# Router with stationary weights in four column groups, turned by a VectorE block transpose

### What does this kernel compute?

```python
x = x + attention(layernorm(x), Wq, bq, Wk, bk, Wv, bv, Wo)   # 16 heads
xn = layernorm(x)
scores = (einsum('btd,ed->bte', xn, router_w) + router_b) / max(temperature, 0.1)   # 8 experts
gates = sinkhorn(scores, iters=3)          # over the experts, then over the tokens of a batch
topk_vals, topk_idx = top_k(gates, 2)
ffn = xn + sum over the two experts of (relu(xn @ wg[e]) * (xn @ wp[e])) @ wo[e] * gate
out = x + ffn     # gate: topk_vals over their sum
```

### What does the change do?

The router's product is turned around: its weights, padded from 8 to 32 columns and cleared once, are the stationary side, and the tokens move. Column group j takes the tokens 32j to 32j+31 of each of the four 128-token tiles and writes partitions 32j to 32j+31, 128 columns. VectorE then transposes each 32x32 block from PSUM into `logits`, one unit after the matmuls, and scales them from there one unit later. The router has one unit, 10, instead of 10 and 11.

```diff
-    ("router", 0, "dve", "routed", (10, 11)),
+    ("router", 0, "dve", "routed", (10,)),
...
-        rwT = sb("rwT", [P, KT, NE], F32)
+        rwT = sb("rwT", [P, KT, 32], F32)
+        logits = sb("logits", [P, TT, 32], F32)
...
                 elif name == "router":
-                    if piece == 0:
-                        for k in range(KT):
-                            wait_emptied(pe, ("xn_cols", k, b))
-                    for t in range(2 * piece, 2 * piece + 2):
-                        for k in range(KT):
-                            last = mm(o[:, t * NE:(t + 1) * NE], xnc[:, k, t * P:(t + 1) * P], rwT[:, k, :],
-                                      k == 0, k == KT - 1)
+                    for k in range(KT):
+                        wait_emptied(pe, ("xn_cols", k, b))
+                    for k in range(KT):
+                        blocks = xnc[:, k, :].rearrange("p (t j r) -> p j t r", t=TT, j=4)
+                        for j in range(4):
+                            last = mm(o[32 * j:32 * j + 32, 0:P].rearrange("p (t r) -> p t r", t=TT), rwT[:, k, :],
+                                      blocks[:, j, :, :], k == 0, k == KT - 1)
...
             act.wait_ge(w_turned, 13)
-            copy(rwT[:, :, :], s1[:, 0, 0:KT * NE].rearrange("p (k n) -> p k n", k=KT)).then_inc(w_copied, 1)
+            act.wait_ge(rw_cleared, 1)
+            copy(rwT[:, :, 0:NE], s1[:, 0, 0:KT * NE].rearrange("p (k n) -> p k n", k=KT)).then_inc(w_copied, 1)
...
                 elif name == "router":
-                    n = routed_in(b - 2)
-                    first, _, _, half = group_of(n)
-                    t0 = (b - 2 - first) * TT
-                    last = nc.vector.scalar_tensor_tensor(
-                        out=sc[:, half, t0:t0 + TT, :], in0=src[:, 0:TT * NE].rearrange("p (t n) -> p t n", t=TT),
-                        scalar=tinv[:, 0:1], in1=per_expert(rbt[:, :], TT), op0=ALU.mult, op1=ALU.add)
+                    wait(dve, logits_set, b - 2)
+                    last = nc.vector.transpose(logits[:, :, :].rearrange("p t n -> p (t n)"), src[:, 0:TT * 32])
                 last.then_inc(job_read[bank], 1)
+
+            def scale_logits(b):
+                n = routed_in(b - 2)
+                first, _, _, half = group_of(n)
+                t0 = (b - 2 - first) * TT
+                wait_emptied(dve, ("router", 0, b))
+                nc.vector.scalar_tensor_tensor(
+                    out=sc[:, half, t0:t0 + TT, :], in0=logits[:, :, 0:NE], scalar=tinv[:, 0:1],
+                    in1=per_expert(rbt[:, :], TT), op0=ALU.mult, op1=ALU.add).then_inc(logits_set, 1)
...
-                        wait_emptied(dve, ("router", 0, first + count - 1 + 2))
+                        dve.wait_ge(logits_set, first + count)
...
+                            if STEP * step + s == (12 if b < B + 1 else 12 + LATE):
+                                scale_logits(b)
...
+            nc.gpsimd.memset(rwT[:, :, :], 0.0).then_inc(rw_cleared, 1)
             nc.gpsimd.memset(ones[:, :], 1.0).then_inc(route_const, 1)
```

More of the change, by code:

```diff
@@ L330, in build @@
         ident_set = sem("ident_set")
+        rw_cleared = sem("rw_cleared")
+        logits_set = sem("logits_set")
         w_turned = sem("w_turned")
```

### Where does the old version spend its time?

The page is one execution under the profiler, slowest core; times in us unless marked ns, Lnnn a source line. Parts: engine busy times, 40 slices in busy tenths (PEclk is TensorE's granted clock), DMA queues, the critical chain, the costliest instruction groups (busy, mean ns, idle before and its releaser), DMA issues.

```text
span 2052.9 us, 29756 instructions
## 1 busy us (share of the span) xinstructions
PE 1910.1 (93%) x9758; PEld 1180.6 (58%) x9759; DVE 1123.9 (55%) x2216; ACT 854.0 (42%) x1576; POOL 815.6 (40%) x962
## 2 busy tenths in 40 slices
PE   5899999999899999999988989999789999999996
PEld 2334444444344444444433348888667888888885
DVE  5688877878887788787897742223111111111111
ACT  2566666656566565566655551111111111111110
POOL 2122322232444232364225524445465444555442
PEclk8999999999999999999999999999999999999998
DMA  3412222221222222222121246455555555665552
GB/s 87 74 55 94 78 77 80 94 71 63 86 77 74 77 77 74 68 79 86 64 76 53 74 133 166 125 149 127 92 123 124 131 148 152 157 154 149 137 147 29
DMA packets 197482, 204.26 MB, mean 99 GB/s; under 512 B 49960, under 2 KB 156448, under 8 KB 197344
## 3 DMA queue, kind: packets, MB, share of 16 engines
q1 hardware_dynamic: 165184, 164.74, 25.7%
q0 software_dynamic: 31360, 37.38, 11.1%
q10 hardware_dynamic: 800, 0.39, 0.1%
HBM read 115.37 MB, written 35.82 MB: 74 GB/s over the span
## 4 chain that ended last, share of the span: by engine, by line
PE 63%; DMA 14%; DVE 9%; issue 6%; ACT 4%; POOL 3%; SPq 0%; ACTq 0%; POOLq 0%; DVEq 0%
PE s L439 17%; PE s L599 14%; PE misc L439 13%; DMA out<-prob,meta 13%; PE pv L439 9%; PE pv L612 7%; DVE mx L1175 4%; ACT prob L829 1%; PE s L589 1%; POOL slots_scratch L1385 1%; ACT qk L762 1%; DVE xn L949 1%; PE misc L489 1%; DVE stats L939 1%; POOL rstd L1337 1%
## 5 line engine op out<-in xcount | busy, mean ns | idle before, releaser
L1175 DVE TENSOR_REDUCE mx<-s 128x1 f32<-128x512 f32 x1024 | 674.5, 681 | 215.0 <-PE s L439 207.3
L829 ACT ACTIVATE prob<-s 128x512 f32<-128x512 f32 x1024 | 593.9, 598 | 453.6 <-PE s L439 451.5
L439 PE MATMUL s<-stacks 101*128 101x512 bf16 (+1 forms) x2048 | 602.1, 387 | 52.4 <-DVE mx L1175 23.5
L599 PE MATMUL s<-xin,wup 128*128 128x256 f32 x2272 | 505.6, 379 | 0.0
L599 PEld LDWEIGHTS s<-xin,wup 128*128 128x128 f32 x2272 | 430.7, 190 | 59.7 <-issue 1.5
L1422 POOL DMA_INDIRECT out<-prob,meta x142 | 225.7, 1590 | 383.7 <-DMA out<-prob,meta 181.7
L439 PEld LDWEIGHTS s<-stacks 101*128 101x128 bf16 (+1 forms) x2048 | 185.8, 100 | 324.5 <-DVE mx L1175 108.5
L861 ACT ACTIVATE xc<-s 128x512 f32<-128x512 f32 x142 | 84.8, 597 | 535.3 <-PE s L599 535.3
L1183 DVE TENSOR_TENSOR qk<-xc,s 128x512 f32<-128x512 f32 x142 | 97.6, 688 | 365.2 <-PE s L599 365.2
L439 PE MATMUL pv<-prob,vau 128*32 128x512 f32 x2048 | 275.0, 609 | 10.0 <-ACT prob L829 8.6
L612 PE MATMUL pv<-wos,qk 128*128 x1136 | 261.5, 383 | 0.9 <-DVE qk L1183 0.9
(11 more groups left out here) (174 smaller groups left out, 1364.8 us busy)
## 6 DMA issues: line engine op xcount, KB each, us to landing
stacks<-parts SPq DMA_DIRECT2D x762, 64.0 KB
wup<-in_L_ffn_wg SPq DMA_DIRECT2D x71, 512.0 KB, 4.3
wup<-in_L_ffn_wp SPq DMA_DIRECT2D x71, 512.0 KB, 5.4
xin<-in_L_attn_x SPq DMA_DIRECT2D x16, 512.0 KB, 4.1
xres<-in_L_attn_x SPq DMA_DIRECT2D x16, 512.0 KB, 4.0
xn_scratch<-xn SPq DMA_DIRECT2D x16, 512.0 KB
out<-xres SPq DMA_DIRECT2D x16, 512.0 KB, 4.3
wos<-in_L_ffn_wo SPq DMA_DIRECT2D x16, 256.0 KB, 2.7
```

Of the source, the lines that this page charges most:

```text
L439: return nc.tensor.matmul(o, l, r, start=start, stop=stop)
L599: last = nc.tensor.matmul(o[half][:, part * TILE:(part + 1) * TILE], wup[:, r % RING, which, k, (2 * half + part) * P:(2 * half + part + 1 ...
L829: nc.scalar.activation(prob[:, t % 2, u % GH, :], s2[:, u % 2, :], ACT.Exp).then_inc(exp_done, 1)
L1175: nc.vector.tensor_reduce(mx[:, g % 2, s % TT, s // TT:s // TT + 1], s1[:, s1_bank(g * STEP + s), :], AX_X, ALU.max)\
```

### How long did it take before?

| | |
|---|---|
| Time, median of 3 runs | 2044.73 us (2041.78 to 2046.27) |
| Time of the profiled execution | 2054.6 us |
| Its span | 2052.9 us |
| Busy over the span | PE 1910.1 us (93%), PEld 1180.6 (58%), DVE 1123.9 (55%), ACT 854.0 (42%), POOL 815.6 (40%) |
| Busy, 0 to 1302 us | PE 1202.94, DVE 973.74, ACT 738.16 |
| Busy, 1302 to 2053 us | PE 707.18, DVE 150.20, ACT 115.86 |
| Chain that ended last | PE 63%, DMA 14%, DVE 9%, issue 6%, ACT 4%, POOL 3% |

### Did it help?

New time over old: 0.9894, so faster.

| | before | after |
|---|---|---|
| Median, first comparison | 2045.5 us (4 runs) | 2021.58 us (4 runs, 2016.99 to 2025.74) |
| Ratio, 95% interval | | 0.9894 (0.9874 to 0.9914), 21.7 us |
| Second comparison, a later session | 2048.53 us (13 runs) | 2028.36 us (4 runs), ratio 0.9904 (0.9879 to 0.9929) |
| Profiled execution, first comparison | 2054.6 us, span 2052.9 | 2019.47 us, span 2017.7 |
| A plain batch (no Sinkhorn steps in it) | 68.59 us | 67.31 us |

The change makes the kernel about 1% faster. A gain in us is here the ratio's share of the median before, 21.7 us with an interval of 17.6 to 25.8 us; the two medians of the first comparison are 23.9 us apart. The two profiled spans are 35 us apart, more than the medians: the execution profiled before was slower than any of the four timed ones.

The account below looks back on a forecast made before the run. TensorE was taken to bound the attention stage most of the time. Savings of 9 us in fourteen attention batches and 0.9 us in each of two beside the experts, together 11 us, gave 2045 - 11 = 2034 us, range 2025 to 2043.

Parts of the forecast that it names:

- TensorE sets the pace: In the attention stage, about 75 us a batch, TensorE was taken as the limit most of the time.
- The router's size: New router's hold on TensorE: 0.7 us a batch against 1.72 before, saving about 1.0 us a batch, 16 us over sixteen.
- The discount for VectorE: VectorE full where the router stands, so only 0.65 us a batch survives in the fourteen attention batches, 9 us.
- three score banks of lead: In the stretch after the router's, TensorE ahead by up to three score banks lets VectorE catch up; no separate size.
- the two routers beside the experts: Two batches routed beside the experts, where TensorE is the limit: 0.9 us saved in each.
- VectorE's transpose: The added 128x128 transpose on VectorE: an estimated 0.2 us a batch, about 3 us of busy time in all.
- The late clearing: Clearing the router weights late, at the kernel's start: may cost half a microsecond, once.
- The other side: Router keeps 1.7 us without group overlap, VectorE delays row maxima 0.3 us a batch: about 2050 us; slower by over 0.2%: 0.05.

### Why the prediction came out too small

**The cause.** The kernel is 21.7 us faster (ratio 0.9894, 0.9874 to 0.9914; in a later comparison 0.9904, 0.9879 to 0.9929) because the router's sixteen matmul instructions of a batch now run in four column groups at once. With the same sixteen instructions and the same 32-column weight loads put into one group, the time was back at 0.9996 (0.9982 to 1.001) of the kernel before, and a plain batch (one without Sinkhorn steps) at 68.60 us, where it is 67.31 in four groups and 68.59 in the kernel before. That kernel also had four smaller transposes on VectorE for one, but TensorE's busy time of the batch rose by as much as the batch. The router then held TensorE 1.84 us; in four groups it holds it 0.55 us, and the old router held it 1.72 us.

**TensorE sets the pace: right.** The prediction took TensorE as the limit of the attention stage. Leaving out half of the old router's sum, with VectorE's work untouched, shortened each plain batch by 0.90 us, where TensorE was held 0.88 us less by the router. Over the whole kernel that run gave back 10.0 us and not 14.4, and why is open.

**The router's size: the first term that was mis-sized.** The new router was taken to hold TensorE for 0.7 us a batch, from the value product's rate plus a margin of 0.2 for its larger number of instructions. It held it 0.55 us. The proportion alone had said 0.50; the margin had no row behind it. Another 0.12 us had no term at all: the new router's 32-column loads start while the value product, which has the same layout, is still running, so its matmuls start 0.88 us after that product's start and not 1.00. The saving was 1.72 - 0.55 + 0.12 = 1.29 us a batch, not 1.0.

**The discount for VectorE: the step that failed.** The prediction said that VectorE was full where the router stands (4.96 of 5.42 us), so almost nothing could be saved inside this stretch, and took 0.65 us a batch of the microsecond as surviving. All of it survived: the stretch itself went from 5.42 to 4.15 us, and the batch from 68.58 to 67.31 us. VectorE was full there from work that need not be done there. It ended the stretch further behind and caught up in the next, where TensorE had kept it waiting: there VectorE was busy 3.24 of 3.71 us, before 2.51 of 3.71. Its waits for score products fell from 11.8 to 10.3 us a batch. The prediction named this way out, three score banks of lead, and then took a third off all the same. How far it is from costing anything is shown by three more transposes of 128x128 a batch on VectorE, 0.62 us of its time: the plain batch stayed at 67.31 us, and the stretch from the first router to the last took 1080.83 us, where the changed kernel had 1080.36 us and, in a second trace, 1078.16 us. For the two routers beside the experts 0.9 us each was taken; between these two the period fell by 1.39 us, from 78.29 to 76.90, at a granted clock of 1.00 in both.

**VectorE's transpose.** It was estimated at 0.2 us. Its record is 0.296 us long, but the next row maximum starts 0.21 us after its start (at 310.52 and 310.31 us), and three in a row take 0.62 us, so 0.2 us was right for the time that it takes from VectorE. The 3 us of busy time foreseen for the whole kernel do not show: 1123.9 us before, 1123.8 after. In the kernel's time it cost nothing.

**The late clearing.** The half microsecond allowed for it, once, is not in the forecast's sum. ScalarE waited 1.4 us for the cleared weights and copied the router weights at 21.7 us instead of 20.5. What that did to the end cannot be read: two traces of the same changed kernel put the first router's logits at 176.49 and 181.05 us.

**The other side.** The strongest rival was that the groups would not overlap for such short matmuls, with 2050 us. Its mechanism did not occur. With all sixteen instructions in one group, where they did not overlap, the kernel took 2048.17 us beside 2048.53 of the kernel before: TensorE's part was priced nearly right (1.84 us for the 1.7), and the 0.3 us a batch that it added for VectorE did not show.

**The sum as it should have stood.** Sixteen routers at 1.29 us are 20.6 us, 2045 - 20.6 = 2024 us; measured were 21.7 us (17.6 to 25.8) and, in the later comparison, 19.7 us. The forecast was 11 us, 2034 us, with 2025 as its lower bound. The two mis-sized points account for 9.6 us: 16 x 0.29 = 4.6 us for the saving of one router, and 16 - 11 = 5 us for the discount. The measured gap is 10.7 us in the first comparison and 8.7 in the later one. The sum takes the plain batch's saving for all sixteen routers. Of the twelve other periods from router to router, five had a granted clock of 1.00 in both traces and fell by 1.18 to 2.03 us; in the other seven the clock was lower in one or both and hides it. Not part of the cause: the old product put into one unit instead of two gained nothing (1.0033, 1.0019 to 1.0046).

### What carries over to other kernels?

Where one engine sets the pace over a whole period, price a cut in its work at its full length, and charge another engine's extra work only where its idle time within reach of the buffers is used up; a stretch of a few microseconds in which it looks full is no limit when the next one has idle time and banks let the work slide. On this kernel's evidence, a product with a handful of output columns is worth turning round if its short side becomes the stationary one in several column groups: it is the groups running together that pay, so check that they do, by the time from the first instruction to the next product and not by the lengths of single rows. Placed right behind another product of the same layout, it also loads its first weights under that product's tail, which was worth 0.12 us here.

### What did the runs show of the hardware?

- Four column groups ran sixteen 128-column float32 instructions in 0.55 us, one group in 1.84 us: 3.3 times. The median length of one instruction's record is 0.273 us in both and tells nothing of this. The Trainium skill's page "TensorEngine Tiling (Array Packing)", section Theoretical Speedup, gives up to 4 times for a dimension of 32 or less; these rows agree.
- The order of the instructions hardly mattered: alternating between groups took 0.55 us, four in a row on each group 0.59 us, where about 1.0 us had been expected.
- Loads of 32 columns behind a product in column groups started 0.30 us after that product's loads, with its matmuls still running (the first load also when all went to one column group); loads of 128 columns waited 0.84 us.
- The record of VectorE's block transpose out of PSUM is 0.296 us long for 128x128 and 0.307 us for 32x128, also where its output lies on other partitions (32 to 127) than its input (0 to 31): with 128 columns in both, a quarter of the partitions took no less. It put off the next instruction by only 0.21 us, and three in a row by 0.62 us.
- The granted clock differs in the same stretch from one kernel to the next, 0.90 and 1.00 between the last two routers, 4.9 us of a single trace. The mean over the span differs by less (0.972 to 0.983 over all executions of all kernels). A difference of 4.9 us is nearly a quarter of this change's gain, and no run here shows what sets it off.
